# Rotations, angles and ranks of a routing phase divided anew among four engines

## The edit

The routing phase's work is divided otherwise.

The ranks come from comparisons at distances 1, 2 and 3 between the nodes. The whole turns and the absolute value for the cosine are made by ScalarE, and two parts of 2 pi are subtracted by VectorE where there were three. The projection writes two sets of three PSUM banks, and VectorE reads q and k there. k's rotation is left as a product with the cosine and one with the sine, both by VectorE, which TensorE adds while it transposes them. GpSimd's loop is gone. The softmax of the slots moves ahead of the tiles.

```diff
-TURN = (6.28125, 1.9350051879882812e-3, 3.0199157e-07)
+TURN = (6.28125, 1.9353071795864769e-3)
...
             def project(n):
-                if n:
-                    pe.wait_ge(read, n)
+                if n >= 2:
+                    pe.wait_ge(products, n - 1)
+                    pe.wait_ge(v_read, n - 1)
                 for i in range(2):
-                    pe.matmul(ps[:, i, :], tile_of(n), wq[:, i * BANK:(i + 1) * BANK], start=True, stop=True)
-                pe.matmul(ps[:, 2, :], tile_of(n), wkv[:], start=True, stop=True).then_inc(projected, 1)
+                    pe.matmul(ps[:, n % 2 * 3 + i, :], tile_of(n), wq[:, i * BANK:(i + 1) * BANK], start=True, stop=True)
+                pe.matmul(ps[:, n % 2 * 3 + 2, :], tile_of(n), wkv[:], start=True, stop=True).then_inc(projected, 1)
             def turn(n, i):
                 pe.wait_ge(rotated[i], n + 1)
-                flat = (qr, kr)[i][n % 2][:].rearrange("p h s k -> p h (s k)")
+                parts = [x[n % 2][:].rearrange("p h s k -> p h (s k)") for x in ((qr,), (kc, ks))[i]]
                 for g in range(QUADS):
                     use = (2 * n + i) * QUADS + g
                     if use >= 2:
                         pe.wait_ge(staged, use - 1)
                     for j in range(4):
-                        mm = pe.transpose(ps[:, 6 + use % 2, j * P:(j + 1) * P], flat[:, 4 * g + j, :], S.ident[:])
+                        into = ps[:, 6 + use % 2, j * P:(j + 1) * P]
+                        if i == 0:
+                            mm = pe.transpose(into, parts[0][:, 4 * g + j, :], S.ident[:])
+                        else:
+                            pe.matmul(into, parts[0][:, 4 * g + j, :], S.ident[:], start=True, stop=False)
+                            mm = pe.matmul(into, parts[1][:, 4 * g + j, :], S.ident[:], start=False, stop=True)
                     mm.then_inc(turned, 1)
...
+            pe.wait_ge(positions, 1)
+            project(1)
             for n in range(NT):
-                if n + 1 < NT:
-                    project(n + 1)
                 turn(n, 0)
                 turn(n, 1)
+                if n + 2 < NT:
+                    project(n + 2)
...
+            def whole_turns(n):
+                act.wait_ge(turns_done, 2 * n + 1)
+                act.activation(turns[n % 2][:], angle[n % 2][:], ACT.Identity, bias=half_up[:, 0:1], scale=1.0 / (2.0 * float(np.pi)))
+                act.drain()
+                act.activation(turns[n % 2][:], turns[n % 2][:], ACT.Identity, bias=half_up[:, 1:2]).then_inc(turns_done, 1)
+            def copy_v(n):
                 act.wait_ge(projected, n + 1)
                 if n >= 2:
-                    for i in range(2):
-                        act.wait_ge(rotated[i], n - 1)
-                for i in range(2):
-                    act.activation(q[n % 2][:, 8 * i:8 * i + 8, :].rearrange("p h d -> p (h d)"), ps[:, i, :], ACT.Copy, scale=-(float(D) ** -0.5))
-                act.activation(k[n % 2][:].rearrange("p h d -> p (h d)"), ps[:, 2, 0:KV * D], ACT.Copy)
-                act.activation(v_sb[:, n, :], ps[:, 2, KV * D:], ACT.Copy).then_inc(read, 1)
+                    act.wait_ge(products, n - 1)
+                high = ps[:, n % 2 * 3 + 2, 0:KV * D].rearrange("p (v d) -> p v d", d=D)[:, :, HALF:]
+                act.activation(minus_k[n % 2][:], high, ACT.Copy, scale=-1.0)
+                act.activation(v_sb[:, n, :], ps[:, n % 2 * 3 + 2, KV * D:], ACT.Copy).then_inc(v_read, 1)
             def sine(n):
                 act.wait_ge(angles, n + 1)
+                if n >= 2:
+                    act.wait_ge(products, n - 1)
                 act.activation(sin[n % 2][:], angle[n % 2][:], ACT.Sin)
-                act.activation(cos[n % 2][:], angle[n % 2][:], ACT.Sin, scale=0.5).then_inc(sines, 1)
-            def stage_out(n):
-                for i in range(2):
-                    if n >= 2:
-                        act.wait_ge(stored[i][n % 2], n // 2 * 16)
-                    for g in range(QUADS):
-                        use = (2 * n + i) * QUADS + g
-                        act.wait_ge(turned, use + 1)
-                        act.activation(stage[i][n % 2][:, 4 * g:4 * g + 4, :].rearrange("k j n -> k (j n)"), ps[:, 6 + use % 2, :], ACT.Copy).then_inc(staged, 1)
+                act.activation(cos[n % 2][:], angle[n % 2][:], ACT.Abs)
+                act.drain()
+                act.activation(cos[n % 2][:], cos[n % 2][:], ACT.Sin, bias=quarter[:, 0:1], scale=-1.0).then_inc(sines, 1)
+            def stage_out(n, i):
+                if n >= 2:
+                    act.wait_ge(stored[i][n % 2], n // 2 * 16)
+                for g in range(QUADS):
+                    use = (2 * n + i) * QUADS + g
+                    act.wait_ge(turned, use + 1)
+                    act.activation(stage[i][n % 2][:, 4 * g:4 * g + 4, :].rearrange("k j n -> k (j n)"), ps[:, 6 + use % 2, :], ACT.Copy).then_inc(staged, 1)
+            act.wait_ge(constants, 1)
             act.wait_ge(logits, 1)
             act.activation(lg[:].rearrange("p a n -> p (a n)"), ps[:, 3, :], ACT.Copy).then_inc(lg_ready, 1)
+            copy_v(0)
+            whole_turns(0)
+            act.wait_ge(deltas, 1)
+            act.activation(frac[:], delta[:], ACT.Exp).then_inc(ends, 1)
             act.preload_act_table_set("trig_and_small")
-            copy_in(0)
             for i, (to, banks) in enumerate(zip(rows, ((6, 7), (3, 5), (6, 7)))):
                 for g in range(2):
                     act.wait_ge(node_turned, 2 * i + g + 1)
-                    act.activation(to[:, g * BANK:(g + 1) * BANK], ps[0:to.shape[0], banks[g], :], ACT.Copy).then_inc(node_ready, 1)
+                    act.activation(to[:, g * BANK:(g + 1) * BANK], ps[0:to.shape[0], banks[g], :], ACT.Copy,
+                                   scale=-(float(D) ** -0.5) if i == 2 else 1.0).then_inc(node_ready, 1)
             sine(0)
             for n in range(NT):
                 if n + 1 < NT:
-                    copy_in(n + 1)
+                    whole_turns(n + 1)
+                if n:
+                    stage_out(n - 1, 1)
+                stage_out(n, 0)
+                if n + 1 < NT:
+                    copy_v(n + 1)
                     sine(n + 1)
-                stage_out(n)
+            stage_out(NT - 1, 1)
...
-            rank_phase_steps(dve, lg[:], gt[:], eq[:], lower[:], rank[:], A, N)
+            for apart in range(1, N):
+                this = beats[:, :, 0:N - apart]
+                dve.tensor_tensor(this, lg[:, :, 0:N - apart], lg[:, :, apart:], ALU.is_ge)
+                dve.drain()
+                dve.tensor_tensor(rank[:, :, apart:], rank[:, :, apart:], this, ALU.add)
+                dve.drain()
+                dve.tensor_tensor(rank[:, :, 0:N - apart], rank[:, :, 0:N - apart], this, ALU.subtract)
+                dve.drain()
             for s in range(SL):
                 dve.tensor_scalar(one[:, :, s, :], rank[:], float(s), None, ALU.is_equal)
             dve.drain()
             dve.tensor_tensor(member[:], one[:, :, 0, :], one[:, :, 1, :], ALU.add).then_inc(members, 1)
...
+            def angle_start(n):
+                dve.tensor_tensor(angle[n % 2][:], bcast(pos[:, n * H:(n + 1) * H, :], 3, HALF), bcast(bcast(freq[:], 1, SL), 1, H), ALU.mult).then_inc(turns_done, 1)
+            def angle_rest(n):
+                dve.wait_ge(turns_done, 2 * n + 2)
                 x = angle[n % 2][:]
-                dve.tensor_tensor(x, bcast(pos[:, n * H:(n + 1) * H, :], 3, HALF), bcast(bcast(freq[:], 1, SL), 1, H), ALU.mult)
-                dve.drain()
-                dve.tensor_scalar(turns[:], x, 1.0 / (2.0 * float(np.pi)), ROUND, ALU.mult, ALU.add)
-                dve.drain()
-                dve.tensor_scalar(turns[:], turns[:], ROUND, None, ALU.subtract)
-                dve.drain()
                 for part in TURN:
-                    dve.scalar_tensor_tensor(out=x, in0=turns[:], scalar=-part, in1=x, op0=ALU.mult, op1=ALU.add)
+                    dve.scalar_tensor_tensor(out=x, in0=turns[n % 2][:], scalar=-part, in1=x, op0=ALU.mult, op1=ALU.add)
                     dve.drain()
                 dve.tensor_scalar(x, x, PI, -PI, ALU.min, ALU.max).then_inc(angles, 1)
...
-            def turn_q(n):
+            def rotate_q(n):
                 c, sn, to_q = cos[n % 2][:], sin[n % 2][:], qr[n % 2]
                 dve.wait_ge(sines, n + 1)
-                dve.tensor_tensor(c, c, c, ALU.mult)
-                dve.drain()
-                dve.tensor_scalar(c, c, -2.0, 1.0, ALU.mult, ALU.add).then_inc(cosines, 1)
-                dve.drain()
-                dve.wait_ge(read, n + 1)
+                dve.wait_ge(projected, n + 1)
                 if n >= 2:
                     dve.wait_ge(turned, (n - 2) * 2 * QUADS + QUADS)
-                lo, hi = bcast(q[n % 2][:, :, 0:HALF], 2, SL), bcast(q[n % 2][:, :, HALF:], 2, SL)
```

(137 more changed lines are left out.)

## The program it belongs to

```python
logits = (x @ wr).reshape(B, N, H, K_NODES).transpose(0, 2, 1, 3)      # N=1024, H=16, K_NODES=4
tk_vals, tk_idx = jax.lax.top_k(logits, 2)
tk_w = jax.nn.softmax(tk_vals, axis=-1)
member = jax.nn.one_hot(tk_idx, K_NODES).sum(axis=-2) > 0
pos = jnp.cumsum(member, axis=2) - member
for n in range(K_NODES):
    c, s = cos_c[pos[..., n]], sin_c[pos[..., n]]
    qr = q * c + _rotate_half(q) * s                                   # D=64, halves of 32
    kr = k * c + _rotate_half(k) * s
    scores = jnp.einsum('bhid,bhjd->bhij', qr, kr) * SCALE             # masked by causal and member[n]
    outs.append(softmax(scores) @ v)
y = (tk_w[..., None] * outs gathered at tk_idx).sum(axis=3)
```

## The kernel as it stood

| | us |
|---|---|
| median of 3 runs | 2961.02 |
| lowest and highest of them | 2857.77, 2970.76 |
| the profiled execution, its own time | 2856.95 |
| its span, on the slowest core | 2855.2 |
| spans of its eight cores | 2835.6 to 2855.2 |

### Its profile

How to read it: one execution, slowest core, us unless ns; L and a number is a source line. 1 busy time by engine, 2 the same in 40 slices (tenths; PEclk the granted TensorE clock), 3 DMA queues, 4 the chain that set the end, 5 groups by cost and what they waited for, 6 DMA issues and landing times. The chain is left out here.

```text
span 2855.2 us, 51515 instructions; the slowest of 8 cores (2835.6 to 2855.2 us)
## 1 busy us (share of the span) xinstructions
PE 2231.5 (78%) x17744; PEld 1476.3 (52%) x17744; DVE 1859.7 (65%) x5016; ACT 1491.7 (52%) x3439; POOL 1091.3 (38%) x1046
## 2 busy tenths in 40 slices
PE   6999958873998433339999999996947588888886
PEld 3555635552555322225666666665735356666665
DVE  4999747662998399926666656652134477777775
ACT  3999727772887123214444444441312366666665
POOL 1000046541000088864455445520010566666662
PEclk7999969995999566669999999998966699999998
DMA  3222020001000012263333343201000311111100
GB/s 111 69 66 65 27 72 20 20 14 53 17 18 14 20 47 81 73 147 80 87 81 78 69 90 77 67 1 60 1 19 2 97 40 29 49 56 49 33 19 14
DMA packets 96987, 144.88 MB, mean 51 GB/s; under 512 B 14365, under 2 KB 64330, under 8 KB 95530
## 3 DMA queue, kind: packets, MB, share of 16 engines
q1 hardware_dynamic: 96474, 141.07, 18.9%
q0 software_dynamic: 256, 0.52, 0.1%
HBM read 103.27 MB, written 24.71 MB: 45 GB/s over the span
## 5 line engine op out<-in xcount | busy, mean ns | idle before, releaser
L762 DVE CUSTOM_DVE_ANT_0 l2a_att_s<-l2a_att_ps,mask 128x128 f32<-128x128 f32 (+7 forms) x256 | 192.3, 755 | 259.5 <-PE l2a_att_ps L656 220.2
L652 PE MATMUL l2a_att_ps<-l2a_att_kT,l2a_att_qT 128*128 128x512 f32 (+3 forms) x768 | 307.5, 510 | 31.3 <-POOL l2a_att_qT L594 29.7
L728 ACT ACTIVATE l2a_att_pT<-l2a_att_ps 128x128 f32<-128x128 f32 (+2 forms) x192 | 94.1, 491 | 366.9 <-PE l2a_att_ps L676 366.9
L603 POOL TENSOR_SCALAR l2a_att_diag<-ident,l2a_att_factor,l2a_weight 128x128 f32<-128x128 f32 x128 | 117.1, 915 | 285.7 <-DVE l2a_att_ratio L773 285.7
L722 ACT ACTIVATE l2a_att_s<-l2a_att_s,l2a_att_least 128x128 f32<-128x128 f32 (+7 forms) x256 | 195.4, 765 | 35.2 <-DVE l2a_att_least L762 35.2
L652 PEld LDWEIGHTS l2a_att_ps<-l2a_att_kT,l2a_att_qT 128*128 128x128 f32 x768 | 127.1, 192 | 117.0 <-issue 108.6
L676 PE MATMUL l2a_att_ps<-l2a_att_diag,l2a_att_s 128*128 128x128 f32 x1152 | 179.0, 292 | 2.3 <-POOL l2a_att_diag L603 2.3
L676 PEld LDWEIGHTS l2a_att_ps<-l2a_att_diag,l2a_att_s 128*128 128x128 f32 x1152 | 142.8, 191 | 40.1 <-issue 34.8
L762 DVE CUSTOM_DVE_ANT_0 l0a_att_s<-l0a_att_ps,l0a_att_bias 128x1024 f32<-128x1024 f32 x128 | 155.4, 1215 | 10.8 <-DMA l0a_att_bias<-l0a_vec 10.5
L1134 PE MATMUL l3f_layers_ps<-l3f_layers_wqkv,l3f_layers_hT 128*128 128x512 f32 x288 | 148.6, 641 | 12.9 <-DMA l3f_layers_wqkv<-in_L_ffn_Wqkv 12.9
L722 ACT ACTIVATE l0a_att_s<-l0a_att_s,l0a_att_least 128x1024 f32<-128x1024 f32 x128 | 148.5, 1160 | 16.8 <-DVE l0a_att_least L762 16.6
(11 more groups left out here) (531 smaller groups left out, 5838.9 us busy)
## 6 DMA issues: line engine op xcount, KB each, us to landing
l2a_att_q_raw<-l2a_q SPq DMA_DIRECT2D x32, 512.0 KB
l0a_att_bias<-l0a_vec SPq DMA_DIRECT2D x16, 960.0 KB
l3f_layers_wqkv<-in_L_ffn_Wqkv SPq DMA_DIRECT2D x6, 1536.0 KB, 8.8
l2a_q<-l2a_route_q_stage SPq DMA_DIRECT2D x8, 1024.0 KB, 5.3
l2a_k<-l2a_route_k_stage SPq DMA_DIRECT2D x8, 1024.0 KB, 5.3
l2a_att_k_raw<-l2a_k SPq DMA_DIRECT2D x16, 512.0 KB
l2a_att_k_raw<-l2a_k SPq DMA_DIRECT2D x32, 256.0 KB
l2a_att_k_code<-l2a_code SPq DMA_DIRECT2D x32, 256.0 KB
```

The costliest lines, as they stand in the source:

```text
L603: pool.tensor_scalar(diag[:, n % DIAGS, :], S.ident[:], factor[:, n % BUFS, 0:1], slot_weight(2 * (n // J) + b)[:, qt, 0:1], ALU.mult, ALU ...
L652: mm = pe.matmul(banks[:, j // BANK, 0:m], qT[b][:, at:at + P], kT[b][:, j:j + m], start=True, stop=(slots == 1))
L728: act.activation(into, source, ACT.Copy).then_inc(pT_ready[i], 1)
L762: dve.tensor_tensor_reduce(s[:, n % BUFS, slot, 0:n_keys], source, add, 1.0, 3.0e38, ALU.add, ALU.min, least[:, n % BUFS, slot:slot + 1]). ...
```

## On the chip

New time over old: 0.968, so faster.

The changed kernel took 2770.22 us (median of 4 runs, 2764.70 to 2782.51). It is faster: a ratio of 0.968, 95% interval 0.9609 to 0.9751. Some executions of the kernel before and of the experiments have one die or both at a lower clock and are longer (2961 to 2971 us for the kernel before); the ratios and all the times given for the experiments leave the clear cases out, so the ratio is not the quotient of this median and the one of the kernel before.

What follows compares the result with a forecast made beforehand. VectorE bounds routing before; after, a loop over TensorE, ScalarE and VectorE at 18.5 to 19 us a tile. Eight tiles save 79, ranks 8, less about 10 idle and 3 or 4: net 73 off 2857, 2784 us, range 2766 to 2890.

Steps and rivals of the forecast that it cites:

- GpSimd stopped: Routing phase: removing GpSimd's loop removes what doubles VectorE's operations, the same square taking 1.22 us against 2.29.
- ranks by comparisons at distances: Ranks in the routing phase, five passes of 2.3 us before: they shrink by about 8 us.
- idle for about 10 us ahead of the first rotation: Start of the tiles: the first sine still waits for the node codes, leaving VectorE idle about 10 us.
- The last turn of k: End of the routing phase: TensorE's final turn of k adds 3 or 4 us.
- the loop over TensorE: Routing tiles: TensorE, ScalarE and VectorE's 17 us span two tiles in 37 to 38, so 18.5 to 19 a tile.
- VectorE alone: Routing tile with GpSimd idle: nine 1024 passes, one clamp and eight k products take 17 to 17.5 us.
- where it closes: End of the TensorE loop: sine, absolute value and sine, 1.07 us each, come before VectorE may overwrite the angle.
- the price of an added pair: TensorE's turn of k in a routing tile: it doubles from 3.7 to 7.5 us.
- A net gain of 73 us: Whole kernel: 79 us from eight tiles and 8 from ranks, less about 10 idle and 3 or 4 at the end.
- The rival that I named: VectorE's routing passes: 2.3 us belongs to broadcast operands; 31 or 32 us a tile, about 2880; slower overall given 0.04.

## Afterwards

### Why the prediction was right, and which steps of it missed

**The main cause is that GpSimd stopped.** In the kernel before, VectorE had a tile every 28.2 us with 1024-element passes at 2.2 to 2.3 us. With GpSimd's k rotation left out from the third tile on and nothing else touched, the same instructions took 1.22 us and the period fell to 16.5 us. Eight tiles at 11.7 us are 94 us, more than the 86.1 us by which the phase became shorter (270.8 to 184.7). The other way round, GpSimd kept busy in the changed kernel on tiles that nobody reads made its phase 221.8 us, and 277.4 when q and k were copied to SBUF as well (191.6 with the copies and GpSimd idle). The Trainium skill, page "SBUF — State Buffer", section "Who interferes with whom", has the rule: "A DVE instruction with two SBUF inputs contends with a GpSimd instruction that reads SBUF". By that rule VectorE's passes with both inputs in SBUF are slowed; the traces agree, with 2.29 us against 1.22 for the same product of q out of SBUF with GpSimd busy and idle.

**The division of the work decided that k came over for nothing.** k's eight products cost VectorE 4.8 us a tile. The turns and the cosine that went to ScalarE gave back 3.9 us a tile: with them back on VectorE the period was 20.3 us against 16.4. One subtraction less gave about 1.3 (three took 3.82 us without GpSimd, two 2.52). So VectorE's tile stayed at the 16.4 to 16.5 us that it had without GpSimd.

**The ranks and the ends.** I had put 8 us for ranks by comparisons at distances; they went from 11.7 to 4.8 us, a gain of 6.9. I had expected VectorE to be idle for about 10 us ahead of the first rotation, because the first sine waits for the node codes, and it was 4.9 us. The last turn of k (the transposing of its 16 heads by TensorE) was to add 3 or 4 us at the end; the stretch behind the last k rotation grew by 3.7.

**The step that missed was the loop over TensorE.** I forecast that the turn of k, the next projection, the turn of q, ScalarE's copies and its sines, joined to VectorE's work of a tile, would bound the phase at 18.5 to 19 us a tile, against 17 to 17.5 for VectorE alone; measured were 17.2 on average and 16.4 without a wait, so VectorE bounded it and the loop added 0.8. The sum itself was off: its terms come to 36.4 to 36.9 us for two tiles, where I wrote 37 to 38. Three more things were wrong in it. First, where it closes: I let VectorE's new angle wait for the next tile's cosine, but it waits for the present one's, and the loop closes a pass later, at the first product of q. Second, TensorE's clock: the granted clock was 0.62 to 0.68 in the tiles before and is 0.70 to 0.98 after. These windows of the changed kernel (us, PE busy, PEld, DVE, ACT, POOL, then the granted clock, DMA share, GB/s) hold two of its turns of k, at either level (1.2 and 2.4 GHz):

```profile
1060.00:1073.00 13.00, 11.46 (x81) 9.55 (x82) 11.71 (x12) 7.54 (x11) 0.00 (x0) 1.00 0.43 131
1078.00:1082.00 4.00, 4.00 (x21) 4.00 (x20) 4.00 (x4) 2.89 (x3) 0.00 (x0) 0.50 0.32 94
```

TensorE had been idle for 3.63 us before the slow one, and for 2.00 before the fast one:

```profile
1060.10 0.49 PE L1632 MATMUL l2a_route_ps<-ident,l2a_route_kc 128*128 128x128 f32 x2 [2.00 <-DVEq L1809]
...
1077.44 0.80 PE L1632 MATMUL l2a_route_ps<-ident,l2a_route_kc 128*128 128x128 f32 x2 [3.63 <-DVEq L1809]
```

At the fast level the projection took 2.6 us (forecast 3.5) and the turn of q 2.5 (3.7). Third, the price of an added pair: I took two matmuls for one transpose, twice 3.7 us. I had 7.5 us for the turn of k.
```profile
1091.00:1119.00 28.00, 10.36 (x38) 7.41 (x38) 27.23 (x16) 8.31 (x14) 23.88 (x13) 0.62 0.25 75
...
1092.50:1109.00 16.50, 8.89 (x38) 5.77 (x38) 15.73 (x17) 8.30 (x14) 0.00 (x0) 0.81 0.62 128
```

There the turn of q starts at the slow level behind 7.63 us of idling, and the turn of k right behind it is at the fast one, with nothing but transposes between:

```profile
1092.62 3.74 PE L1625 MATMUL l2a_route_ps<-ident,l2a_route_qr 128*128 128x128 f32 x16 [7.63 <-DVE l2a_route_qr L1764]
1096.38 2.67 PE L1625 MATMUL l2a_route_ps<-ident,l2a_route_kr 128*128 128x128 f32 x16
```

The granted clock (before the last two columns) in the two turns:

```profile
1092.60:1095.90 3.30, 3.28 (x15) 2.91 (x16) 3.07 (x4) 1.46 (x3) 0.00 (x0) 0.50 0.00 0
1096.00:1099.00 3.00, 2.89 (x20) 1.92 (x19) 2.85 (x3) 2.58 (x5) 0.00 (x0) 0.98 0.27 79
```

So the same transposes and projections standing closer together are enough for a good part of the rise. What the matmuls in place of k's transposes add to it, no run separates.

**The total.** A net gain of 73 us was forecast, 86 is what the phase gave; 2784 us was forecast, 2770.22 measured. Of the 13 us between the gains about 5 are the shorter idle time ahead of the first rotation and about 8 the tiles. On the profiled core the attention and later phases took 12.8 us longer than before (1623.1 against 1610.3), so its span shows 74.5 us only. Over the eight cores the later phases took 1604 to 1624 us after and 1606 to 1617 before; I take the difference for the spread between cores, and no run was spent on it.

**The rival that I named**, that a pass takes 2.3 us for its broadcast operands and not for GpSimd, is refuted: with q and k in SBUF, broadcast as before, and GpSimd idle the products took 1.22 us.

### What to carry to other kernels

Before work is handed to GpSimd, look at the durations of VectorE's passes with and without it in the same trace: here 24 us of GpSimd's help a tile cost VectorE 11.7 us on a path that VectorE bounds, and VectorE does the eight products in 4.8, with the additions left to TensorE. Where GpSimd has to run beside VectorE, let VectorE read one of two inputs in PSUM: with GpSimd busy nearly all the time the phase took 221.8 us so, and 277.4 with q and k copied to SBUF, of which the copies themselves cost about 7 (191.6 against 184.7 with GpSimd idle). Price TensorE's added instructions by their count in the trace, and their loops at both clock levels.

### What the runs showed of the hardware

- With one input in PSUM a product of VectorE is untouched by a busy GpSimd: 1.21 us for 1024 elements and 0.68 for 512. With both in SBUF it takes 2.29 and 1.75 beside it, and 1.22 and 0.68 with GpSimd idle.
- The loss goes by the instruction more than by the element: 1.07 us on a pass of 1.22 us and 1.07 on one of 0.68, and 0.91 on the clamp of 0.69 with one tensor input (1.60). GpSimd's own operation took 1.26 to 1.30 us next to products out of PSUM. The short instructions lose most: k's products became 2.6 times as long, the q products 1.9 times.
- GpSimd loses as well. Its 512-element products of k in the kernel before took 1.25 us when VectorE had finished, and 2.26 beside it (1.84 to 2.05 on average over the phase):

```profile
1220.03 2.26 POOL L1823 TENSOR_TENSOR l2a_route_kr<-l2a_route_k,l2a_route_cos 128x512 f32<-128x512 f32 x1
...
1228.51 1.25 POOL L1823 TENSOR_TENSOR l2a_route_kr<-l2a_route_k,l2a_route_cos 128x512 f32<-128x512 f32 x1
```

- The Trainium skill, page "SBUF — State Buffer", section "SBUF: two separate sides", calls the shared ports an exclusive lock held for a whole instruction. The loss of 1.07 us at both lengths fits that, being near one GpSimd operation of 1.25 us; but neither side is simply shut out, as both were slowed, VectorE's pass to 2.29 us and GpSimd's to 2.26.
- TensorE's granted clock rose from 0.50 to 0.98 behind sixteen f32 transposes and no matmul, after 7.63 us of idling.
